# Taking the high and the low values of layer two in one 512-column product, with the two halves of a bank added afterwards

**Profile.** The page is one execution under the profiler, slowest core; times in us unless marked ns, Lnnn a source line. Parts: engine busy times, 40 slices in busy tenths (PEclk is TensorE's granted clock), DMA queues, the critical chain, the costliest instruction groups (busy, mean ns, idle before and its releaser), DMA issues.

```text
span 456.7 us, 7154 instructions
## 1 busy us (share of the span) xinstructions
PE 441.7 (97%) x2468; PEld 385.2 (84%) x2468; DVE 344.7 (75%) x622; ACT 261.7 (57%) x416; POOL 183.9 (40%) x172
## 2 busy tenths in 40 slices
PE   7999979999999999999899999999999999999995
PEld 6888868888888888888688888999899999999995
DVE  3646989766787878789954789688788878888863
ACT  4546645585456555683632568566566657666540
POOL 2100000444444164445694004555275516555585
PEclk9999989999999999999999999999999999999999
DMA  8908888888768878989022388989788898888311
GB/s 277 244 17 228 228 248 256 241 212 211 216 169 229 233 210 213 241 236 221 3 75 64 102 245 237 236 229 253 230 233 234 238 250 201 232 244 222 100 24 46
DMA packets 45443, 89.42 MB, mean 196 GB/s; under 512 B 9180, under 2 KB 17248, under 8 KB 41312
## 3 DMA queue, kind: packets, MB, share of 16 engines
q1 hardware_dynamic: 44416, 88.57, 72.3%
q10 hardware_dynamic: 928, 0.40, 0.3%
q0 software_dynamic: 64, 0.00, 0.0%
HBM read 63.25 MB, written 25.69 MB: 195 GB/s over the span
## 4 chain that ended last, share of the span: by engine, by line
PE 79%; DVE 9%; ACT 4%; issue 3%; POOL 2%; DMA 2%; SPq 0%; POOLq 0%; DVEq 0%; ACTq 0%
PE psum L1011 35%; PE psum L1031 17%; PE psum L1060 16%; PE psum L991 4%; PE psum L981 4%; DVE chunk_max L693 3%; POOL ring L325 2%; ACT probs L461 2%; DMA turned<-x_columns 2%; DVE turned L752 2%; DVE mix L723 1%; ACT bands L470 1%; PE psum L995 1%; PE psum L964 1%; PE psum L1043 1%
## 5 line engine op out<-in xcount | busy, mean ns | idle before, releaser
L325 POOL TENSOR_TENSOR ring<-turned,ring 128x512 fp32r<-128x512 f32 x120 | 155.9, 1331 | 249.3 <-ACT ring L452 249.3
L1011 PE MATMUL psum<-x_hl,q_hl 128*128 128x512 f32 x768 | 182.5, 393 | 2.6 <-ACT probs L461 2.3
L1011 PEld LDWEIGHTS psum<-x_hl,q_hl 128*128 128x128 f32 x768 | 143.9, 190 | 32.6 <-issue 3.4
L461 ACT ACTIVATE probs<-psum,exp_bias 128x2048 f32<-128x2048 f32 x32 | 63.1, 1972 | 92.5 <-DVE exp_bias L703 92.4
L693 DVE TENSOR_REDUCE chunk_max<-psum 128x1 f32<-128x512 f32 x128 | 84.1, 684 | 26.6 <-PE psum L1011 26.1
L1060 PE MATMUL psum<-v_hl,ring 128*128 128x256 f32 x768 | 95.9, 285 | 0.9 <-POOL ring L325 0.9
L1060 PEld LDWEIGHTS psum<-v_hl,ring 128*128 128x128 f32 x768 | 93.1, 192 | 1.5 <-POOL ring L325 1.4
L1031 PE MATMUL psum<-ring,v_hl 128*128 128x512 f32 x384 | 90.1, 391 | 1.6 <-ACT ring L452 1.4
L470 ACT ACTIVATE bands<-mix 32x512 f32<-32x512 f32 x120 | 75.5, 629 | 19.8 <-DVE mix L723 17.5
L1031 PEld LDWEIGHTS psum<-ring,v_hl 128*128 128x128 f32 x384 | 71.6, 188 | 17.9 <-issue 1.8
L723 DVE SCALAR_TENSOR_TENSOR mix<-probs,inv_sum,mix 128x512 f32<-128x512 f32 x120 | 82.2, 747 | 1.1
(11 more groups left out here) (78 smaller groups left out, 245.2 us busy)
## 6 DMA issues: line engine op xcount, KB each, us to landing
mix<-adj SPq DMA_DIRECT2D x128, 256.0 KB, 5.4
band_scratch<-mix SPq DMA_DIRECT2D x60, 192.0 KB, 3.4
bands<-band_scratch SPq DMA_DIRECT2D x60, 192.0 KB, 2.9
band_scratch<-mix SPq DMA_DIRECT2D x60, 128.0 KB, 3.0
bands<-band_scratch SPq DMA_DIRECT2D x60, 128.0 KB, 2.8
band_scratch<-mix SPq DMA_DIRECT2D x60, 64.0 KB, 2.6
bands<-band_scratch SPq DMA_DIRECT2D x60, 64.0 KB, 2.8
turned<-x_columns SPq DMA_DIRECT2D x4, 512.0 KB, 7.3
```

Source lines behind the costliest of these rows:

```text
L325: pool.tensor_tensor(ring_block(jj, 1), turned_block(jj), ring_block(jj, 0).bitcast(F32), ALU.subtract).then_inc(pool_lo, 1)
L461: nc.scalar.activation(to, of, ACT.Exp, bias=exp_bias[:, n % 2:n % 2 + 1], scale=1.0, accum_out=row_sum[:, n % 2:n % 2 + 1]).then_inc(expe ...
L1011: ins = nc.tensor.matmul(psum[:, c, :], q_hl[:, gg % 2, a, jc, t * P:(t + 1) * P], x_hl[:, b, jc, c * BANK:(c + 1) * BANK], start=(i == 0 ...
```

**Starting point.**

| | before |
|---|---|
| median of 3 runs (lowest to highest) | 458.63 us (458.44 to 459.8) |
| profiled execution: time, span of the core | 458.54 us, 456.7 us |
| TensorE busy | 441.7 us, 97% |
| VectorE busy | 344.7 us, 75% |
| ScalarE busy | 261.7 us, 57% |
| GpSimd busy | 183.9 us, 40% |
| mean granted TensorE clock | 0.995 |
| share of the chain that ended last: TensorE, VectorE, ScalarE | 79%, 9%, 4% |

**Reference program.**

```python
def _layer(x, cooccur, wq, bq, wk, bk, wv, bv, scale):
    q = x @ wq.T + bq
    k = x @ wk.T + bk
    v = x @ wv.T + bv
    att = jax.nn.softmax(jnp.einsum('ac,bc->ab', q, k) * scale, axis=-1)
    att = att + cooccur
    return jax.nn.relu(att @ v)
...
x = _layer(x, cooccur, wq0, bq0, wk0, bk0, wv0, bv0, scale) + (x @ wres.T + bres)
x = _layer(x, cooccur, wq1, bq1, wk1, bk1, wv1, bv1, scale) + x
...
x = _layernorm(x + _L0_gnn_ref(x, adj, ...), axis=-1)
```

**Change tried.** For tiles 16 to 30, the high part of the turned attention is multiplied by high and low values together: one product of 512 columns, high values into the first half of the bank and low values into the second, in place of two products of 256 columns. The low part is multiplied by the high values as before, into the first half. ScalarE copies the second half to SBUF (`keep_low`), placed after `quarters_of(n - 3)` and before `softmax(n)`. VectorE adds the first half to it, and the former operation of `keep_rows` then reads that sum. The bank is free again for TensorE when the halves are added. Tile 31 is worked as before.

```diff
+        low_rows = turned[:, GROUP - 1, 2].rearrange("p (k c) -> p k c", k=2)
+        def mixed_low_ps(n):
+            return psum[:, 6 + n % 2, D:2 * D]
...
+            def keep_low(n):
+                act.wait_ge(mixed, ENTRIES + (n - TILES + 1) * QUARTER)
+                if n >= TILES + 2:
+                    act.wait_ge(rows_kept, n - TILES - 1)
+                nc.scalar.activation(low_rows[:, n % 2], mixed_low_ps(n), ACT.Copy).then_inc(low_kept, 1)
...
                 if n > TILES + GROUP:
                     copy_own(n - 1)
                 quarters_of(n - ROWS_LAG)
+                keep_low(n - ROWS_LAG - 1)
                 if n == ALL - 1:
                     order_adj(n)
                 softmax(n)
                 keep_rest(n - 2)
             act.wait_ge(combined, ALL * CHUNKS)
             quarters_of(ALL - 3)
+            keep_low(ALL - 4)
             keep_rest(ALL - 2)
             keep_rest(ALL - 1)
             quarters_of(ALL - 2)
+            keep_low(ALL - 3)
             quarters_of(ALL - 1)
+            keep_low(ALL - 2)
...
                 dve.wait_ge(rest_kept, m)
-                dve.wait_ge(mixed, ENTRIES + m * QUARTER)
-                nc.vector.scalar_tensor_tensor(rows, mixed_ps(n), 0.0, rows, ALU.max, ALU.add).then_inc(rows_kept, 1)
+                if n < ALL - 1:
+                    dve.wait_ge(low_kept, m)
+                    nc.vector.tensor_tensor(low_rows[:, n % 2], mixed_ps(n), low_rows[:, n % 2], ALU.add).then_inc(halves_added, 1)
+                    dve.wait_ge(halves_added, m)
+                    sums = low_rows[:, n % 2]
+                else:
+                    dve.wait_ge(mixed, ENTRIES + m * QUARTER)
+                    sums = mixed_ps(n)
+                nc.vector.scalar_tensor_tensor(rows, sums, 0.0, rows, ALU.max, ALU.add).then_inc(rows_kept, 1)
...
                 if m >= 2:
-                    pe.wait_ge(rows_kept, m - 1)
+                    pe.wait_ge(halves_added, m - 1)
+                wide = n < ALL - 1
+                both = psum[:, 6 + n % 2].rearrange("p (h c) -> p h c", h=2)
...
                         for part in range(QUARTER):
+                            j, at_rest = q * QUARTER + part, ring[:, jj % RING, b, part * P:(part + 1) * P]
+                            if b == 0 and wide:
+                                ins = nc.tensor.matmul(both, at_rest, v_hl[:, :, j], start=(j == 0), stop=False)
+                                continue
                             for a in range(2 - b):
-                                ins = nc.tensor.matmul(mixed_ps(n), ring[:, jj % RING, b, part * P:(part + 1) * P],
-                                                       v_hl[:, a, q * QUARTER + part], start=(q + b + part + a == 0),
-                                                       stop=(q == QUARTER - 1 and b == 1 and part == QUARTER - 1))
+                                ins = nc.tensor.matmul(mixed_ps(n), at_rest, v_hl[:, a, j], start=(j == 0 and b == 0 and a == 0),
+                                                       stop=(j == BLOCKS - 1 and b == 1))
```

More of the change, by code:

```diff
@@ L205, in two_layer_attention @@
         pool_lo, dve_lo, rows_kept = sem("pool_lo"), sem("dve_lo"), sem("rows_kept")
+        low_kept, halves_added = sem("low_kept"), sem("halves_added")
         z_kept, rest_turned, rest_kept = sem("z_kept"), sem("rest_turned"), sem("rest_kept")
```

**After the run.** Run time went up by 6.0%.

| | before | after |
|---|---|---|
| median (lowest to highest) | 458.56 us (458.44 to 459.8) | 486.45 us (484.55 to 486.85) |
| ratio, 95% interval | 1 | 1.0601, 1.0584 to 1.0619 |
| profiled execution: time, span | 458.54 us, 456.7 us | 484.55 us, 482.8 us |
| TensorE, VectorE, ScalarE, GpSimd busy | 97%, 75%, 57%, 40% | 93%, 73%, 55%, 38% |

The account below looks back on a forecast made before the run. A loop through softmax, combine, ScalarE's copies and maxima was to replace TensorE as bound: 13.5 us a tile against 11.4. Eleven periods add 20 to 23 us, the first tile 2, the end under 1 back: 480 us, 469 to 486.

Parts of the forecast that it names:

- TensorE's saving: TensorE in layer two: 16 wide products for 32 narrow ones save 0.19 us a tile, under 3 us over 15 tiles.
- the loop replaces TensorE as the bound: Softmax, combine, ScalarE's copies and maxima close a loop some 2 us slower a tile; TensorE idles about that long.
- tiles with new queries don't hide it: In tiles followed by new queries, twelve more wide products wait for a copy behind softmax, so the delay stays.
- The size of the loop: Softmax to softmax: 13.5 us, perhaps 13.3 where maxima overlap, against 11.4; eleven periods give 20 to 23 us.
- VectorE's stretch behind the copied half: VectorE after ScalarE's low-half copy: added operation about 0.45 us, then 1.31 us to the first maximum.
- The first tile and the end: First tile adds some 2 us, its delay only partly fitting into waits for scores; the end gives under 1 back.
- The way to the other side: Low half is there before VectorE needs it, TensorE stays the bound: 458.6 - 3 = 456 us; faster given 5%.

**Why the prediction had the right cause and too small a loss.**

**The main cause.** The kernel took 27.9 us more, 486.45 us, since VectorE may not take a tile's maxima before ScalarE has copied the low half, and that copy stands behind the four ring copies in ScalarE's list. A loop through `softmax`, `combine`, ScalarE's copies and the maxima then takes 13.68 us a tile, where TensorE's own work took 11.44 us. With the copy moved ahead of the four ring copies and nothing else changed, the kernel took 463.87 us: 22.6 us of the loss are the place of this one copy, together with what it makes VectorE run into. With the narrow products put back and the waits kept it took 487.01 us, and with the copy done by VectorE 460.69 us, so the wide products are not the cause, and the added work is at most a small part of it. The 5.3 us that stay with the copy moved are not shown piece by piece: there VectorE still waited 1.22 us a tile for the copied half, its normalization took 0.72 us beside GpSimd for 0.38 alone, and a tile took 11.52 us.

**TensorE's saving: right mechanism, a little large.** The prediction took 16 wide products for 32 narrow ones to save 0.19 us a tile. Where TensorE was the bound, in the kernel in which VectorE makes the copy, the products of a tile went from 5.75 to 5.60 us, so 0.15 us. In the changed kernel nothing of it is seen in the period, as TensorE waits for `softmax` each tile.

**That the loop replaces TensorE as the bound: right.** The chain that ended last went from 79% to 48% TensorE, and VectorE sat idle for the copied half for 40.3 us in all. That tiles with new queries don't hide it was right too: the first such period went from 14.16 to 16.42 us, as much more as the others.

**The size of the loop: this is the step that failed.** The prediction summed the loop to 13.5 us, "perhaps 13.3", from durations of the kernel before, and drew 20 to 23 us for eleven periods; the trace has 13.68 us in most tiles and 24.9 us in sum. The term that failed is VectorE's stretch behind the copied half, which was put at its old length with nothing for GpSimd. From `softmax` to the ring copies 5.92 us were measured for 5.91, and the copies are as they were. But from the added operation to the first maximum it is 319.65 - 317.46 = 2.19 us, where 0.45 + 1.31 = 1.76 us were taken. The durations came from tiles in which VectorE did this work before GpSimd had started, as the kernel before shows (normalization, then GpSimd's first subtraction):

```profile
312.07 0.38 DVE L785 TENSOR_SCALAR y<-y,mean_var,inv_std 128x256 f32<-128x256 f32 x1
...
312.57 5.04 POOL L325 TENSOR_TENSOR ring<-turned,ring 128x512 fp32r<-128x512 f32 x4 [5.27 <-ACT ring L452]
```

Behind the new wait it falls into GpSimd's subtractions. The ReLU and add, now with two SBUF operands, took 0.51 us in place of 0.42, and the normalization 0.70 in place of 0.38. The maxima, one after another in 2.47 us, took 0.3 us less than the sum of 13.5 us allowed. That these two errors nearly met is luck: the sum was 0.14 us short, and the missing term is 0.43.

What holds VectorE is GpSimd: with GpSimd made to wait for VectorE's statistics, and nothing taken away, the two operations returned to 0.42 and 0.38 us, the loop fell to 13.25 us, the "perhaps 13.3" of the prediction, and the kernel to 483.48 us. With the low half copied after two of the four ring copies the first of them took even 1.56 us, and the kernel 485.63 us, nearly the time of the changed kernel although ScalarE was done 1.1 us earlier; with GpSimd's wait it took 470.41 us. So the loop of the changed kernel is better read as: 5.92 us to the first ring copy, 0.71 to GpSimd's first subtraction, 4.12 to the end of the normalization just behind the third, 2.93 to the next `softmax`, in sum 13.68. The Trainium skill, SBUF — State Buffer, section Who interferes with whom, says that a VectorE instruction with two SBUF inputs contends with a GpSimd one that reads SBUF, that `tensor_scalar` can too, and that the pair of ports is an exclusive lock and not a shared rate. The trace agrees: in the tiles read one by one VectorE's operations end 0.14 to 0.28 us behind the end of a subtraction (in the changed kernel the third subtraction ends at 319.59 us and the normalization at 319.73) and aren't slowed in proportion; those that read PSUM (0.42 us for the addition, 2.47 us for four maxima) are not touched.

**The first tile and the end: wrong in size, in both directions.** The prediction added 2 us for the first tile; it was 0.5 us. For the end it took under 1 us off; the end grew by 0.7 us. The two errors, 1.5 us too much and up to 1.7 too little, cancel by luck. At the end TensorE, which before came to the turning of the last tile straight from its products, had waited 3.53 us for VectorE, and worked at half the clock. Timeline rows of the kernel before and, in a fence of its own, of the changed kernel:

```profile
430.27 2.03 PE L1072 MATMUL psum<-ident,probs 128*128 128x128 f32 x16
```

```profile
455.13 3.65 PE L1102 MATMUL psum<-ident,probs 128*128 128x128 f32 x16 [3.53 <-DVE probs L735]
```

And the changed kernel in stretches of 2 us: length of the stretch, busy us (count) of TensorE, its weight loads, VectorE, ScalarE and GpSimd, then the granted clock, the DMA share, GB/s:

```profile
454.00:456.00 2.00, 0.86 (x4) 0.90 (x5) 1.93 (x4) 0.28 (x2) 0.00 (x0) 0.56 0.00 0
456.00:458.00 2.00, 2.00 (x12) 2.00 (x11) 2.00 (x4) 0.99 (x2) 0.28 (x1) 0.50 0.03 8
```

**The total.** 480 us was predicted with 469 to 486; 486.45 us lies 0.45 us over the range. The prediction's own terms add up to some 480 to 483 us, so 480 stood at their low end. The eleven periods account for 2 to 5 us of the miss, the first tile and the end for little in sum. Another 1.9 us lie between the profiled execution (484.55 us) and the median. A likely part of it is a clock drop in the middle of layer two: with the low half copied after two ring copies the twelve products for new queries took 4.60 us after a wait of 2.32 us, at a clock of 0.52, and with the narrow products put back 4.61 us after 2.17 us, where they took 3.02 us in the profiled execution of the changed kernel after a wait of 2.31 us. The first period with new queries then took 17.97 us for 16.42. That the other executions of the changed kernel had this drop is not shown; their mean clock was lower, 0.971 twice and 0.974, against 0.978.

**The way to the other side** was that the low half is there before VectorE needs it, with 456 us. No kernel measured here gained. With the copy ahead of the ring copies it took 463.87 us, as the loop, at 11.52 us a tile, was still longer than the 11.29 us that a tile with wide products took where TensorE was the bound. With VectorE's own copy TensorE did stay the bound in most tiles, but it took 460.69 us: the profiled execution was 1.6 us ahead by tile 30, then lost 1.4 us in the next tile and 1.1 us behind it to VectorE's added work, GpSimd and a slower end.

**What to carry to other kernels.**

- Before an operation is put into the list of an engine with spare time, look at what stands ahead of it there and who waits for it: here 0.36 us of work behind 2.20 us of copies made a loop through ScalarE's and VectorE's lists longer than the work of the engine that was the bound, every tile.
- A duration read from the trace is good for the time at which it was read. When a change moves VectorE's SBUF work in time, look whether GpSimd runs there. Count operations such as the two here (the one on two SBUF operands and the normalization) up to the end of a GpSimd instruction instead of adding their durations.
- A saving on the bounding engine of 0.15 us in a tile of 11.4 us is worth only what no new wait on the others takes back.

**What the runs showed of the hardware.**

- A VectorE operation of 128x256 with two SBUF operands took 0.42 us with GpSimd idle, and 0.51 or 1.56 us beside GpSimd's subtractions of 1.3 to 1.5 us, by where in them it began; the normalization took 0.38 us alone and 0.70 us beside them, up to 1.38 us at the end of the kernel. Begun just before the end of a subtraction (348.70 us, the end at 348.72), an operation ended only behind the whole next one; it took 1.55 us in the mean of eleven tiles. GpSimd pays too: the subtraction behind it took 1.47 us, where the others took 1.30 to 1.34. GpSimd's spans in a profile are rough, so the ends hold to some tenths of a us.
- TensorE was granted 0.52 of its clock in the stretch from 326 to 328 us, behind a wait of 2.32 us, in one kernel, and kept the full clock behind one of 2.31 us at the same place of another; behind 3.53 us it was granted half. The levels are 1.2 and 2.4 GHz. The Trainium skill, TensorE: Matmul & The Clock Gate, section What's actually happening, gives 1.2 GHz to an engine that was idle; the halved clock behind the waits of 3.53 and 2.32 us agrees, and why it stayed full behind the one of 2.31 us is not shown.
